# Attention steps in ten batches of two or three units, with five buffers of probabilities

### What does this kernel compute?

```python
def attention(x):                        # x is 2 x 1024 x 512, already normalised
    q, k, v = split(x @ w_qkv + b_qkv)   # 16 heads of 32
    scores = einsum('bqhd,bkhd->bhqk', q, k) / 32 + slope[h] * (key - query)
    scores = where(key <= query, scores, lowest)
    return (softmax(scores) @ v).reshape(B, S, H) @ w_proj + b_proj
x = x + layernorm(attention(layernorm(x)))
x = x + layernorm(shared_and_routed_experts(layernorm(x)))    # 8 experts, top 2
```

### What was edited?

Steps 0 to 6 are cut into ten batches, of 2, 2, 3, 3, 2, 2, 2, 3, 3 and 2 units, where there were twelve of two; step 7 keeps its twelve. The 32 maxima of a step are spread over a window of ten batches in proportion to the units, one of them in the window's first batch; in a batch one maximum stands ahead of each unit's scores and the rest behind them. Five buffers of probabilities are used in turn by steps 0 to 6, four by step 7. ScalarE copies a finished group out behind the exponentials of the batch that follows it. The batches in which GpSimd writes table pieces, biases and weights are renumbered.

```diff
-BATCHES = NS // 2
+SIZES = [[2, 2, 3, 3, 2] * 2] * (STEPS - 1) + [[2] * (NS // 2)]
+BATCH = [(it, list(range(sum(sizes[:b]), sum(sizes[:b + 1])))) for it, sizes in enumerate(SIZES)
+         for b in range(len(sizes))]
+BATCHES = len(SIZES[0])
+CUT_BATCHES = (STEPS - 1) * BATCHES
...
-MAX_PER_BATCH = [1, 2, 3, 3, 3, 3, 3, 3, 3, 3, 3, 2]
...
-            first, counts = 0, [(NM - u + n - 1 - k) // n for k in range(n)]
-        for g, count in zip(range(first, end), counts):
-            at[g] += [(it, k) for k in range(u, u + count)]
-            u += count
+        u, window = (EARLY, range(end)) if it == 1 else (0, range(end - BATCHES, end))
+        if it > 1:
+            at[window[0]], u, window = [(it, 0)], 1, window[1:]
+        start, total, done = u, sum(len(BATCH[g][1]) for g in window), 0
+        for g in window:
+            done += len(BATCH[g][1])
+            last = start + (NM - start) * done // total
+            at[g] += [(it, k) for k in range(u, last)]
+            u = last
...
-        window = range(at[n - 2][-1] + 1, at[n][0])
+        window = range(at[n - 2][-1], at[n][0])
+        window = window[1:] if len(window) > 2 else window
...
+SLOTS = 5
+LAST_STEP = (3, 0, 1, 2)
+
+def seat(it, v):
+    return (it * NS + v) % SLOTS if it < STEPS - 1 else LAST_STEP[v % len(LAST_STEP)]
+
+SEAT = [seat(*divmod(n, NS)) for n in range(STEPS * NS)]
+
+def seat_before(n):
+    return max((m for m in range(n) if SEAT[m] == SEAT[n]), default=None)
...
-                    if e == 0 and it * NS + v >= 4:
-                        act.wait_ge(b_pv, it * NS + v - 3)
+                    before = seat_before(it * NS + v)
+                    if e == 0 and before is not None:
+                        act.wait_ge(b_pv, before + 1)
...
-                for at in units[0:1]:
-                    max_scores(*at)
...
-                scores_of(it, 2 * b)
-                for at in units[1:2]:
-                    max_scores(*at)
-                scores_of(it, 2 * b + 1)
-                if g in SHIFT_AT:
-                    transpose_shifts(SHIFT_AT[g])
-                for at in units[2:]:
+                for n, v in enumerate(units):
+                    for at in maxima[n:n + 1]:
+                        max_scores(*at)
+                    scores_of(it, v)
+                    if n == 1 and g in SHIFT_AT:
+                        transpose_shifts(SHIFT_AT[g])
+                for at in maxima[len(units):]:
                     max_scores(*at)
...
-                    of, last = divmod(g - 1, BATCHES)
-                    for v in (2 * last, 2 * last + 1):
+                    of, earlier = BATCH[g - 1]
+                    for v in earlier:
                         values_of(of, v)
```

More of the change, by code:

```diff
@@ L118 @@
 NS, NM = len(SCORE_UNITS), len(MAX_UNITS)
-BATCHES = NS // 2
+SIZES = [[2, 2, 3, 3, 2] * 2] * (STEPS - 1) + [[2] * (NS // 2)]
[3 more added lines that the diff above has]
+CUT_BATCHES = (STEPS - 1) * BATCHES
 EARLY = 3
 SHIFT_AHEAD = 3
-MAX_PER_BATCH = [1, 2, 3, 3, 3, 3, 3, 3, 3, 3, 3, 2]
 def spread_maxima():
-    at = [[] for _ in range(STEPS * BATCHES)]
+    at = [[] for _ in BATCH]
     for it in range(1, STEPS):
         end = it * BATCHES - SHIFT_AHEAD
-        first, u, counts = end - BATCHES, 0, MAX_PER_BATCH
-        if it == 1:
-            n, u = end, EARLY
-            first, counts = 0, [(NM - u + n - 1 - k) // n for k in range(n)]
-        for g, count in zip(range(first, end), counts):
-            at[g] += [(it, k) for k in range(u, u + count)]
-            u += count
+        u, window = (EARLY, range(end)) if it == 1 else (0, range(end - BATCHES, end))
[7 more added lines that the diff above has]
+            u = last
         assert u == NM
@@ L157 @@
 VALUE_BANK = 7
-INVERT_AT = 5
+INVERT_AT = 4
 SHIFT_BANK, SHIFT_COLS = 2, slice(3 * P, 4 * P)
@@ L186, in table_batches @@
           for it in range(STEPS) for h in range(4)]
-    pieces = [[] for _ in range(STEPS * BATCHES)]
+    pieces = [[] for _ in BATCH]
     for n in range(4 + 2, 4 * STEPS):
-        window = range(at[n - 2][-1] + 1, at[n][0])
+        window = range(at[n - 2][-1], at[n][0])
+        window = window[1:] if len(window) > 2 else window
         for k in range(PIECES):
@@ L195 @@
 PIECES = 4
[L196 to L199, removed]
+BIASES_AT = 3
+WEIGHTS_AT = {2: 2, 3: 1, 7: 2, 8: 1}
+WEIGHTS_FROM = 2 * BATCHES
+HEADS_AT = {CUT_BATCHES - 5: (0,), CUT_BATCHES - 4: (1,), CUT_BATCHES - 2: (2, 3)}
+SLOTS = 5
[5 more added lines that the diff above has]
+    return max((m for m in range(n) if SEAT[m] == SEAT[n]), default=None)
 PIECES_AT = table_batches()
@@ L358, in build @@
             ones = place(a, "ones", [P, HD], F32)
-            probs = place(a, "probs", [P, 4, 2, CH], F32)
+            probs_four = place(a, "probs", [P, SLOTS - 1, 2, CH], F32)
             raw = place(a, "raw", [P, 2, HALVES, CH], F32)
@@ L362, in build @@
             recips = place(a, "recips", [P, HD], F32)
-            place(a, "clear_of_b", [P, 6336], F32)
+            place(a, "clear_of_b", [P, 5120], F32)
+            probs_last = place(a, "probs_last", [P, 2, CH], F32)
+            place(a, "clear_of_v_out", [P, 192], F32)
             alibi = [alibi0, place(a, "alibi1", [P, S], F32)]
@@ L460, in build, with probs_of @@
         number_s = lists[:, 144:144 + TILES].rearrange("p (s o) -> p s o", o=1)
+        def probs_of(it, v):
+            n = SEAT[it * NS + v]
+            return probs_four[:, n, :, :] if n < SLOTS - 1 else probs_last[:, :, :]
         def q_of(it):
@@ L929, in biases, with cut @@
                 last.then_inc(b_kbias, 1)
-            def cut(g, n):
-                it, v = divmod(2 * g + n, NS)
+            def cut(it, v):
                 if not cut_apart(it, v):
@@ L936, in cut @@
                 wait_alone(pool, b_exp, (it * NS + v) * 2 + 2)
-                block = probs[:, v % 4, :, 0:P]
+                block = probs_of(it, v)[:, :, 0:P]
                 pool.affine_select(block, block, [[0, 2], [1, P]], ALU.is_ge, no_weight, 0,
@@ L969, in _ @@
             no_weight = pool.to_reg(0.0)
-            for g in range((STEPS - 1) * BATCHES):
+            for g in range(CUT_BATCHES):
                 it, b = divmod(g, BATCHES)
                 if g:
-                    for n in range(2):
-                        cut(g - 1, n)
+                    for v in BATCH[g - 1][1]:
+                        cut(BATCH[g - 1][0], v)
                 for piece in PIECES_AT[g]:
@@ L984, in _ @@
                     normalise_group(0, group)
-            for n in range(2):
-                cut((STEPS - 1) * BATCHES - 1, n)
+            for v in BATCH[CUT_BATCHES - 1][1]:
+                cut(STEPS - 2, v)
             for k in range(2):
@@ L1087, in exps @@
                     act.wait_ge(b_st, (it * NS + v) * 2 + e + 1)
-                    if e == 0 and it * NS + v >= 4:
-                        act.wait_ge(b_pv, it * NS + v - 3)
-                    act.activation(probs[:, v % 4, e, 0:width], ps[:, score_bank(v, e), 0:width], ACT.Exp,
+                    before = seat_before(it * NS + v)
+                    if e == 0 and before is not None:
+                        act.wait_ge(b_pv, before + 1)
+                    act.activation(probs_of(it, v)[:, e, 0:width], ps[:, score_bank(v, e), 0:width], ACT.Exp,
                                    bias=key_bias[it % 2][:, 2 * pair + e, j - 4 * qc + 4:j - 4 * qc + 5],
@@ L1110, in copy_out, with act_batch @@
                 act.copy(raw[:, g // 2, g % 2, :], ps[:, VALUE_BANK, :]).then_inc(b_raw, 1)
-            def act_step(it):
-                for v in range(NS):
+            def act_batch(g):
+                it, units = BATCH[g]
+                for v in units:
                     if it == STEPS - 1 and v in ROOTS_AT:
@@ L1116, in act_step @@
                     exps(it, v)
[L1117 to L1122, removed]
+                    if v == units[0] and g in SHIFT_AT:
+                        shift_rows(SHIFT_AT[g])
+                if g:
+                    of, earlier = BATCH[g - 1]
+                    if earlier[-1] in GROUP_END:
+                        copy_out(of, GROUP_END[earlier[-1]])
             shift_rows(0)
@@ L1127, in _ @@
                 act.wait_ge(v_stored[s], 16 * CHUNKS)
-            for it in range(STEPS):
-                act_step(it)
+            for g in range(len(BATCH)):
+                act_batch(g)
             copy_out(STEPS - 1, 3)
@@ L1839, in values_of @@
                         last = pe.matmul(ps[row:row + HD, VALUE_BANK, q0 - CH * qc:CH], lhsT,
-                                         probs[:, v % 4, e, 0:width], start=j == 0,
+                                         probs_of(it, v)[:, e, 0:width], start=j == 0,
                                          stop=j == 4 * qc + 3, tile_position=(0, row))
@@ L1861, in pe_batch @@
             def pe_batch(g):
-                it, b = divmod(g, BATCHES)
-                units = MAX_AT[g]
```

(7 more changed lines are left out.)

### What did one profiled run look like?

One profiled execution on the slowest core, in us unless ns is written; L12 is line 12 of the kernel. 1 busy time (PEld: TensorE's weight loads), 2 busy tenths in 40 slices (PEclk: granted clock), 3 DMA queues, 4 the chain that ended last, 5 costly groups with the idle time before them and its releaser, 6 DMA issues. The chain is left out here.

```text
span 810.3 us, 13889 instructions
## 1 busy us (share of the span) xinstructions
PE 745.6 (92%) x4436; PEld 475.6 (59%) x4450; DVE 473.8 (58%) x1170; ACT 376.8 (46%) x712; POOL 309.7 (38%) x409
## 2 busy tenths in 40 slices
PE   4999999989999999999999999899998789999974
PEld 4878787754545454545455443465756667777743
DVE  6534447765666666666666325467778537545166
ACT  5221212125656565656565737345477634444011
POOL 6300041383564757575756312014453700000671
PEclk9999999969999999999999999999999799999978
DMA  8844775670435788878983143252642459973374
GB/s 279 320 161 168 258 258 179 212 175 11 107 77 124 127 169 154 170 141 177 270 171 70 43 150 119 80 150 112 247 176 78 163 125 233 303 194 96 100 259 181
DMA packets 108355, 133.45 MB, mean 165 GB/s; under 512 B 51392, under 2 KB 70464, under 8 KB 107264
## 3 DMA queue, kind: packets, MB, share of 16 engines
q1 hardware_dynamic: 86304, 106.84, 46.1%
q0 software_dynamic: 15728, 19.73, 11.7%
q10 hardware_dynamic: 6256, 6.03, 2.2%
HBM read 84.53 MB, written 50.59 MB: 167 GB/s over the span
## 5 line engine op out<-in xcount | busy, mean ns | idle before, releaser
L1299 DVE CUSTOM_DVE_ANT_0 ps<-ps,alibi 128x1024 f32<-128x1024 f32 (+7 forms) x256 | 191.6, 777 | 107.0 <-PE ps L1735 80.5
L1090 ACT ACTIVATE probs<-ps,key_bias 128x512 f32<-128x512 f32 (+3 forms) x384 | 193.3, 583 | 120.2 <-PE ps L1813 107.8
L914 POOL TENSOR_SCALAR alibi<-rel_b,slp 128x256 f32<-128x256 f32 x128 | 116.8, 923 | 145.5 <-DVE xn_a L1272 77.6
L1839 PE MATMUL ps<-probs,ones 128*32 128x512 f32 (+3 forms) x768 | 146.1, 501 | 0.0
L1839 PE MATMUL ps<-probs,v_st 128*32 128x512 f32 (+3 forms) x672 | 126.7, 497 | 0.2 <-ACT raw L1110 0.2
L1735 PE MATMUL ps<-k_st,q_st 96*128 96x512 f32 (+3 forms) x288 | 95.6, 386 | 9.1 <-DVE rowmax L1299 7.8
L1735 PEld LDWEIGHTS ps<-k_st,q_st 96*128 96x128 f32 x288 | 47.6, 188 | 64.4 <-DVE rowmax L1299 47.2
L1813 PE MATMUL ps<-q_st,k_st 98*128 98x512 f32 (+3 forms) x288 | 78.4, 361 | 4.4 <-ACT probs L1090 3.8
L938 POOL TENSOR_SCALAR_AFFINE_SELECT probs<-probs 128x256 f32<-128x256 f32 x112 | 45.1, 406 | 85.9 <-ACT probs L1090 84.3
L1024 POOL DMA_INDIRECT res_t<-results_by_tile,result_c x32 | 30.3, 948 | 114.0 <-issue 114.0
L1839 PEld LDWEIGHTS ps<-probs,v_st 128*32 128x32 f32 x672 | 34.0, 110 | 59.5 <-issue 38.0
(11 more groups left out here) (194 smaller groups left out, 1284.1 us busy)
## 6 DMA issues: line engine op xcount, KB each, us to landing
qk_split<-qk_out SPq DMA_DIRECT2D x32, 512.0 KB, 3.4
q_st<-qk_split SPq DMA_DIRECT2D x36, 256.0 KB, 4.4
k_st<-qk_split SPq DMA_DIRECT2D x36, 256.0 KB, 6.5
results_by_tile<-ro ACTq DMA_DIRECT2D x23, 256.0 KB, 4.3
w13r<-in_w POOLq DMA_DIRECT2D x16, 352.0 KB, 5.9
v_rows<-v_out SPq DMA_DIRECT2D x16, 256.0 KB, 2.0
attended<-raw SPq DMA_DIRECT2D x16, 256.0 KB, 3.4
att_c<-attended SPq DMA_DIRECT2D x4, 1024.0 KB, 7.1
```

What stands on the lines that cost most here:

```text
L914: pool.tensor_scalar(alibi[h % 2][:, cols], rel_b[:, cols], slp[:, it % GROUPS, h:h + 1], None, ALU.mult).then_inc(b_alibi, 1)
L1090: act.activation(probs[:, v % 4, e, 0:width], ps[:, score_bank(v, e), 0:width], ACT.Exp, bias=key_bias[it % 2][:, 2 * pair + e, j - 4 * qc ...
L1299: dve.tensor_tensor_reduce(scores, scores, alibi[h % 2][:, S - width:S], 1.0, -3e38, ALU.add, ALU.max, rowmax[:, h, i:i + 1]).then_inc(b_m ...
L1839: last = pe.matmul(ps[row:row + HD, VALUE_BANK, q0 - CH * qc:CH], lhsT, probs[:, v % 4, e, 0:width], start=j == 0, stop=j == 4 * qc + 3, t ...
```

### How fast was the old version?

| | |
|---|---|
| median of 3 runs | 814.18 us (813.5 to 818.67) |
| the profiled execution | 812.07 us, span 810.3 us |
| TensorE busy | 745.6 us, 92% of the span |
| VectorE, ScalarE, GpSimd busy | 473.8, 376.8, 309.7 us |
| TensorE waiting for the row maxima of VectorE, 190 to 465 us | 8.7 us in 25 waits |
| TensorE matmul groups of `values_of`, all of them | 146.1 us (ones) and 126.7 us (v) busy |

### What happened to the run time?

New time over old: 1.0284, so slower.

The changed kernel takes 837.86 us (median of 4 runs, 836.79 to 839.15) against 813.93 us before: the ratio is 1.0284, with a 95% interval of 1.0252 to 1.0316. It is 24 us slower, outside the predicted range, and on the other side.

A forecast was written before the change was run, and what follows sets the result against it. The prediction took TensorE to bound the attention steps: 4.2 us from fewer round trips plus 1.0 us from fewer maxima waits minus 0.7 us for loads gives 4.5 us less, 809.7 us, with a range of 805.0 to 814.0 us.

The forecast's parts named there:

- the other side of the sum: In the attention steps: tighter loads set against the gains, 0.7 us taken off over five steps.
- The saving, 4.2 us for 14 fewer round trips: TensorE, scores to values and back: 0.30 us (0.11 plus 0.19) for each of 14 batches removed, 4.2 us less.
- TensorE bounds the attention steps: Attention steps: TensorE busy 39.33 of 40.75 us, VectorE, ScalarE and GpSimd near 26 us each, so TensorE sets the end.
- Loads, 0.7 us taken off: First maximum, 8 to 9 us after release: a slow k load can hold TensorE about 1 us; 0.7 us over five steps.
- The rival named for the other side: Maxima wait 1 us for q and k, or bias tables, at both step halves: about 820 us; slower by over 1%: 0.06.
- Row maxima, "should change little", 1 us gained: TensorE's 8.7 us of waits for row maxima change little, third maximum two scores behind the first; fewer batches gain 1 us.
- The fifth buffer of probabilities: Between ScalarE and TensorE: keeps ScalarE from waiting within pairs of three-unit batches; no size given.

### Why was the prediction wrong?

**The main cause.** The loss of 2.8% (837.9 against 813.9 us) comes from the cut of a step into ten batches. With twelve batches, the reciprocal at its old place and all the rest of the change kept, the kernel took 1.0000 (0.9978 to 1.0021) of the time before; with ten it took 1.0284. The ten batches bring TensorE to three things before they are ready, and each makes it wait: the k load of the next step, the PSUM banks that ScalarE frees for a third unit, and the row maxima. Stretches at half clock follow some of these waits. Measured from start to start of TensorE's matmuls, a step grew by 3.24 us on the mean of five: what stands above the shortest distance of each kind grew by 1.01 us at the first maximum behind values (the load), 0.91 us ahead of scores and 0.50 us at other maxima, 1.43 us stand in stretches at half clock, and 0.60 us were saved.

**The step that failed** is the other side of the sum. The forecast set a saving of 4.2 us and 1 us fewer waits for row maxima against 0.7 us for the loads, and nothing for the score banks or the clock. Over five steps the loads cost 5.1 us, the maxima 2.5 us more and not less, the score banks 4.6 us and the half clock 7.2 us, against 2.0 us saved in the shortest distances.

**Which of them weighs most** depends on what else is slow. With row maxima over 128 keys only, so that VectorE had time to spare, the changed kernel with its ten batches took 812.4 us and the kernel before with its twelve 792.1 us; starting the next step's maxima one batch later, behind the load, brought the ten to 802.9 us. There the load wait and the clock behind it were 1.4 of the 2.2%, the largest part, if all of that gain is put down to them. With full maxima the same shift of the window brought only 0.4% (837.9 to 834.5 us), which isn't clear of noise: 32 maxima then stood in nine batches, and the waits for VectorE grew from 15.1 to 28.5 us. So the terms above say where the time stood, not what would be gained by taking one away.

**The saving, 4.2 us for 14 fewer round trips between kinds of matmul.** Right in kind, too large, and small beside the rest. The bare distances between starts (the shortest of each kind and width) fell by 0.40 us a step, which is 0.20 us for each of the two round trips removed, where 0.30 us was forecast. The distance of 0.37 us from a maximum's matmul of 384 columns to values, from which 0.19 us were taken, is not the bare one: the shortest of that kind in these traces are 0.26 us.

**"TensorE bounds the attention steps", from 39.33 us busy in 40.75 us.** As the ground for pricing only TensorE's own work, this failed too. The busy share of TensorE is modelled and covers short waits. VectorE is 26 us busy in a step and yet helps to pace it: with row maxima over 128 keys only the kernel before ran in 792.1 us, 22 us less, although only 8.7 us of waits for row maxima were listed. In a step the distances at maxima stood 4.2 us above the shortest; the short maxima left 0.8 us at full clock. The order explains it, though no run changed the number of places: two places in PSUM hold two maxima, so VectorE can work behind TensorE only by two while the values run, and must do the others between the scores. So a slice of TensorE's time saved need not be time saved.

**Loads, 0.7 us taken off.** The mechanism was named and the moment was nearly right (8 to 9 us after release was said, 8.5 us was measured), but the size was wrong. The landing median that was added to the last issue, 5.3 us, is that of q and k loads together; the k loads alone had 6.3 us in the kernel before. With the 2.7 us to the last issue that makes about 9.0 us, later than the 8.5 us at which the maximum comes, so a load at its median is late, and not only a slow one. In four places TensorE could go on 9.3 to 10.2 us after the release: four waits were listed, 4.2 us together, the longest 1.66 us. The rival named for the other side, load waits at both halves of a step, had the right kind of wait at one half, and a total of 820 us that was too low: it had no clock in it.

**Row maxima, "should change little", 1 us gained.** Wrong in sign. The forecast looked at the third maximum of a batch, but the cut brings batches with four and five; of five, the last two stand behind the last scores with nothing between them. In steps 1 to 6 the fifth maximum of the fourth batch waits 0.79 to 0.81 us for VectorE, and in two of these six steps the clock fell right behind it.

**The third unit's scores were not looked at.** The fifth buffer of probabilities was, but the four score banks were not: a third unit in a row must wait until ScalarE has read the first. In the timeline its two matmuls took 0.85 us from start to start where a pair takes 0.46 us. Putting all maxima that were left in such a batch ahead of it brought nothing (804.2 against 802.9 us, both with row maxima over 128 keys and the window a batch later), so how much of the 0.8% that these lost against twelve batches is due to it stays open. In the distances, maxima behind scores or maxima took 1.5 us a step more there than with twelve batches, and scores 0.8 us more.

**The clock was left out.** In the profile before, it was at 2.4 GHz from 190 to 465 us. After, the records show it at 1.2 GHz for 3.4, 3.4, 6.8 and 3.4 us, behind waits of 0.81, 0.81 and 1.66 us and, in the last case, behind a batch of three units that waited 0.55 us for ScalarE. Other waits of the same kind and length had no such stretch behind them, and the twelve-batch kernel with all the rest of the change had 3.4 us of it as well, so what makes the clock fall isn't settled here. The distances in the three stretches that lie in the five steps exceed the bare ones by 7.2 us (1.43 x 5) for 13.6 us at half clock. The Trainium skill, "TensorE: Matmul & The Clock Gate", section Terms, puts the penalty at the throttled time times one minus the ratio; by that rule, as an estimate, it would be 6.8 us, and the trace agrees. The Trainium skill, "TensorE: Matmul & The Clock Gate", section "What's actually happening", found only two values of the ratio in three kernels, four and eight of eight. The trace agrees: each change of the clock in it is between half and full, and a window of 5 us at 0.66 holds 3.4 us at half.

### What carries over to other kernels?

Before removing overhead from the busiest engine, take the distances between the starts of its instructions, not its busy share: where they exceed the shortest distance of the same kind, something else may pace it, even if its busy share is 96%. Before making batches fewer and longer, look at every buffer between two engines, the PSUM banks and the early loads as well as the SBUF buffer: here a fifth SBUF buffer brought nothing with twelve batches, and with ten, once no maximum waited for its load, the waits for VectorE grew instead. And a short wait on TensorE may cost as much again by its clock: behind one of 1.66 us came 6.8 us at half clock; at 7.2 us lost in 13.6 us, as measured above, that is about 3.6 us, an estimate.

### What did the runs show of the hardware?

- TensorE's clock can halve behind short waits in a stretch that is otherwise dense: waits of 0.81 us were followed by 3.4 us at 1.2 GHz in two steps (280.7 and 325.1 us), while waits of 0.79 to 0.81 us in the same place of the program were not in the other steps (238.0, 369.8, 415.5 and 458.7 us). The changed kernel with earlier released loads differed by 6 to 8 us between runs: 826.8 us at a granted clock of 0.975, 832.9 us at 0.966, 834.6 us at 0.968.
- The waits view can understate waits between dense matmuls. 8.7 us of waits for row maxima were listed in the kernel before, and 22 us went with row maxima over 128 keys only.
- The first maximum found its k load late although the k loads landed in 6.4 us at the median, against 6.3 us before: six issues on one queue, 1.3 to 2.6 us for the three of q and 1.4 to 1.6 us for the three of k, come before that time begins for the last.
